# Rounding the turned tokens out of PSUM on ScalarE, and a down product moved ahead of batch 1's first up product

## The chip, the cores and the metric

The kernel runs on one core of a Trainium2 chip. The metric is the device time of one execution in microseconds, given as the median of several runs. A profiled execution has its own device time, and beside it a span, which is the time from the first to the last instruction that the profiler recorded on the core.

## The reference

The layer is a cross attention followed by a mixture-of-experts block, for 4 batches of 512 tokens of width 128. Cut to what matters:

```
x = x + xattn(layernorm(x), ctx, ctx, W_out, b_out)          # 77 keys per batch
xt = layernorm(x)                                            # "the normalized tokens"
probs = softmax(xt @ router_w.T);  gate = the 4 largest of 16 probs, else 0
routed = sum over 16 experts of down_e(gelu(up_e(xt)) * gate_e)
shared = sum over  2 experts of down_s(gelu(up_s(xt)))
out = x + shared + routed                                    # all in float32
```

The hidden width of an expert is 64, so that two experts make one chunk of 128 hidden rows. There are 9 chunks for each batch (chunk 0 of a batch is the shared pair, which takes no gate) and 36 chunks in all, numbered g = 0 to 35; g // 9 is the batch b, and g % 9 the chunk c in it.

## The kernel before

Everything is written by hand: each engine has its own program, and the engines wait for each other on semaphores. A token block of a batch is [128 partitions x 512]; j counts the four 128-token tiles in it. The work goes in a ring over g. In step g, TensorE issues the up product of chunk g into a PSUM bank, ScalarE applies the GELU to it (`act_r`, line 429), the vector engine multiplies it by the gates that lie in a PSUM bank `gb` (`gated_r`, line 642), and five steps later (LAG = 5) TensorE issues the down product of that chunk (line 756), which adds up in the PSUM bank `down`. Within a step the up product stands ahead of the down product of chunk g - 5. The up products use three banks in turn (`bank_a`, `up0`, `up1`), so that up(g) waits for the GELU of chunk g - 3.

Between these steps stand the stages of the next batch: the tables of step numbers at the head of the file (SCORES, HEAD, ATTN, X1, NORM, XNT, SPLIT, CHOOSE, EXPL, GATE, GATET and others) say at which g each engine does that stage. For batch b the normalized tokens (`xn2`, line 508) are turned by TensorE into `bank_b` (`transpose_xn`, line 701). For batch 0 the up product takes them as plain float32 from `xn_f`. For batches 1 to 3 an up product is made of three faster products in the rounded type float32r: tokens and weights are each split into a rounded part (`_hi`) and the remainder (`_lo`), and up = up_hi·xn_hi + up_hi·xn_lo + up_lo·xn_hi (lines 739 to 741).

The split of the tokens before: ScalarE copies `bank_b` into `xn_f` (line 377), the vector engine rounds `xn_f` to `xn_hi` (line 514), and then subtracts the two to get `xn_lo` (line 516):

```
dve.wait_ge(xnf_ready, upto(b))
nc.vector.tensor_copy(xn_hi[:, b, :], xn_f[:, b % 2, :]).then_inc(xnhi_ready, 1)
dve.wait_ge(xnhi_ready, b)
nc.vector.tensor_tensor(xn_lo[:, b, :], xn_f[:, b % 2, :], xn_hi[:, b, :].bitcast(f32), ALU.subtract)
```

The router runs on the vector engine behind the split (CHOOSE and GATE, lines 525 to 560): `lmax`, `below`, `dlog`, `top`, `left`, then with the exponentials `expl` from ScalarE (line 391) `chosen`, `esum`, `gnum`, `resum`, and last `gate_wide`, which TensorE turns into the bank `gb` (`spread_gates`, line 712). When a batch's nine down products are done, `finish` adds them to the tokens (`result`, line 576), and the next batch's first down product waits for that. The attention weights `prob` of the next batch (line 336) are turned into the same `bank_b` (`transpose_prob`, line 681).

Of the kernel before, what the change touches and what calls it, by code (L numbers as in the profile page):

```python
# [11 lines left out]
P = 128  # L12
# [16 lines left out]
LAG = 5  # L29
# [42 lines left out]
def upto(b):  # L72

    return b + 2
# [8 lines left out]
def xattn_moe_kernel(nc, first, xT0, weights, rest, pairs, upT, downT, out):  # L83
# [4 lines left out]
    with ctx:  # L88
# [68 lines left out]
        xn2 = sb("xn2", [P, B, J, D])  # L157
        xn_hi = sb("xn_hi", [P, B, S], f32r)
        xn_lo = sb("xn_lo", [P, B, S], f32r)
        xn_f = sb("xn_f", [P, 2, S])  # L160
        NSENT = 4
        lmax = sb("lmax", [P, B, J])
        below = sb("below", [P, B, J, N_ROUTED])
# [163 lines left out]
        @block.scalar  # L327
        def _(act):
            nc.scalar.preload_act_table(ACT.Exp)

            def softmax_exp(b):

                for i, share in enumerate(shares(b)):
                    act.wait_ge(nbias_ready, i + 1 if b == 0 else upto(b))
                    for j in share:
                        nc.scalar.activation(prob[:, b, j, :], tiles(score_ps[b][i], W_KEYS)[:, j, 0:KEYS], ACT.Exp,  # L336
                                             bias=nbias[:, b, j:j + 1], scale=rs1[:, b, j:j + 1],
                                             accum_out=den[:, b, j:j + 1]).then_inc(prob_tiles, 1)

            def copy_logits(b):  # L340

                for i, share in enumerate(shares(b)):
                    t = slice(share.start, share.stop)
                    nc.scalar.copy(tokens_wide(b)[:, t, 0:N_ROUTED],
                                   tiles(score_ps[b][i], W_KEYS)[:, t, KEYS:]).then_inc(xl_ready, 1)

            def means_of_tokens(b):

                act.wait_ge(ld_pair[b - 1], 16)
                for j in range(J):  # L350
                    nc.scalar.activation(waste[:, 0, j, :], tokens(b)[:, j, :], ACT.Copy, scale=-1.0 / D,
                                         accum_out=nmean[:, j:j + 1]).then_inc(nmean_tiles, 1)

            def squares_of_tokens(b):

                for j in range(J):
                    act.wait_ge(nmean_tiles, j + 1)
                    nc.scalar.activation(waste[:, 1, j, :], tokens(b)[:, j, :], ACT.Square, bias=nmean[:, j:j + 1],
                                         accum_out=ssq[:, j:j + 1]).then_inc(ssq_tiles, 1)

            def columns(share):
                return slice(share.start * P, share.stop * P)

            def copy_probT(b):
                share, i = shares(b)[-1], len(shares(b)) - 1
                act.wait_ge(probT_done, upto(b))
                nc.scalar.copy(probT[:, b, columns(share)],
                               turn_ps[b][i][0:KEYS, columns(share)]).then_inc(probT_ready, 1)

            def copy_xnT(b):  # L370
                if b == 2:
                    act.wait_ge(up_chunks, C)
                elif b > 2:
                    act.wait_ge(xnlo_ready, b - 2)
                for i, share in enumerate(shares(b)):
                    act.wait_ge(xnT_done, i + 1 if b == 0 else upto(b))
                    nc.scalar.copy(xn_f[:, b % 2, columns(share)],  # L377
                                   turn_ps[b][i][:, columns(share)]).then_inc(xnf_ready, 1)
                    if b == 0 and i == 0:
                        act.wait_ge(ld_up, 16)  # L380
                        up_high(0)
                        up_high(1)

            def up_high(third):

                part = slice(LOW_PARTS * third, LOW_PARTS * (third + 1))
                nc.scalar.copy(up_hi[:, part, :], up_f[:, part, :]).then_inc(uphi_ready, 1)

            def router_exp(b):
                act.wait_ge(dlog_ready, b + 1)  # L390
                nc.scalar.activation(expl[:, b, :, :], dlog[:, b, :, 0:N_ROUTED], ACT.Exp).then_inc(expl_ready, 1)

            softmax_exp(0)
            copy_logits(0)
            copy_probT(0)
            means_of_tokens(1)
            squares_of_tokens(1)
            act.wait_ge(kcrest_done, 1)
            nc.scalar.copy(kc_rest[:, :], rest_ps[:, 0:(B - 1) * W_KEYS]).then_inc(kcrest_ready, 1)
            copy_xnT(0)  # L400
            softmax_exp(1)
            copy_logits(1)
            router_exp(0)
            nc.scalar.preload_act_table(ACT.Gelu)
            for g in range(N_CHUNKS):
                if (b := stage_batch(g, PROBT_COPY)) is not None:
                    copy_probT(b)
                if g == UP_LAST[0]:
                    up_high(2)
                if (b := stage_batch(g, XNT)) is not None:  # L410
                    copy_xnT(b)
                if (b := stage_batch(g, EXPL)) is not None:
                    nc.scalar.preload_act_table(ACT.Exp)  # L413
                    if b == 1:
                        softmax_exp(2)
                        copy_logits(2)
                        router_exp(1)
                    else:
                        router_exp(b)
                        if b + 1 < B:  # L420
                            softmax_exp(b + 1)
                            copy_logits(b + 1)
                act.wait_ge(up_chunks, g + 1)
                if g >= N_ACT:
                    if (g - N_ACT) % C:
                        act.wait_ge(gated_chunks, GATED.index(g - N_ACT) + 1)
                    else:
                        wait_source_free(act, g - N_ACT)
                nc.scalar.activation(act_r[:, g % N_ACT, :], up_bank[g][:, :], ACT.Gelu).then_inc(act_chunks, 1)  # L429
            act.wait_ge(last_ready, 3)  # L430
            nc.scalar.dma_start(out[B - 1, :, 2, :], result[:, B - 1, 2, :]).then_inc(last_stored, 16)
# [3 lines left out]
        def _(dve):  # L435
# [72 lines left out]
                    nc.vector.tensor_scalar(xn2[:, b, j, :], x1[:, b, j, N_ROUTED:], mv2[:, b, j, 0:1], rs2[:, b, j:j + 1],  # L508
                                            ALU.subtract, ALU.mult).then_inc(xn2_tiles, 1)

            def split_xnT(b):

                dve.wait_ge(xnf_ready, upto(b))
                nc.vector.tensor_copy(xn_hi[:, b, :], xn_f[:, b % 2, :]).then_inc(xnhi_ready, 1)
                dve.wait_ge(xnhi_ready, b)
                nc.vector.tensor_tensor(xn_lo[:, b, :], xn_f[:, b % 2, :], xn_hi[:, b, :].bitcast(f32),  # L516
                                        ALU.subtract).then_inc(xnlo_ready, 1)

            def over_experts(v):
# [105 lines left out]
            for g in range(N_CHUNKS + LAG):  # L625
                if (b := finished_batch(g)) is not None:
                    finish(b)
                if (b := stage_batch(g, SPLIT)) is not None:
                    split_xnT(b)
                if (b := stage_batch(g, CHOOSE)) is not None:  # L630
                    router_logits(b)
                    router_top(b)
# [28 lines left out]
        def _(pe):  # L661
# [12 lines left out]
                    last.then_inc(scores_done, 1)  # L674

            def transpose_prob(b, i=0):
                if b:
                    pe.wait_ge(xnf_ready, upto(b - 1))
                for j in shares(b)[i]:
                    pe.wait_ge(prob_tiles, J * b + j + 1)  # L680
                    last = nc.tensor.transpose(turn_ps[b][i][0:KEYS, j * P:(j + 1) * P], prob[:, b, j, :], ident)
                last.then_inc(probT_done, 1)
# [34 lines left out]
            def up_half(g, i):  # L717

                pe.wait_ge(xnf_ready, i + 1)
                share = shares(0)[i]  # L720
                cols = slice(share.start * P, share.stop * P)
                return nc.tensor.matmul(up_bank[g][:, cols], up_f[:, g, :], xn_f[:, 0, cols], start=True, stop=True)

            def up(g):
                b, c = g // C, g % C
# [2 lines left out]
                if b == 0:  # L728
                    if g == 0:
                        up_half(g, 1).then_inc(up_chunks, 1)  # L730
                    else:
                        nc.tensor.matmul(up_bank[g][:, :], up_f[:, c, :], xn_f[:, 0, :], start=True,  # L732
                                         stop=True).then_inc(up_chunks, 1)
                    return
                if b == 1 and c % LOW_PARTS == 0:
# [8 lines left out]
            def down(g):  # L744
# [4 lines left out]
                    pe.wait_ge(out_ready, b)  # L749
                if c == 0 and b == B - 1:  # L750
                    pe.wait_ge(x1_tiles, J * B)
                    pe.wait_ge(xnf_ready, upto(B - 1))
                    pe.wait_ge(gated_chunks, (C - 1) * (B - 1))
                wait_source(pe, g)
                for j in range(J):
# [63 lines left out]
            for g in range(N_CHUNKS + LAG):  # L819
# [7 lines left out]
                    transpose_xn(b)  # L827
                if (b := stage_batch(g, GATET)) is not None:
                    spread_gates(b)
                if 0 < g < N_CHUNKS:  # L830
                    up(g)
                if g == GATE0:
                    spread_gates(0)
                if 0 <= g - LAG < N_CHUNKS:
                    if g == LAG:
                        pe.wait_ge(ld_down, 16)
                    down(g - LAG)
# [42 lines left out]
```

## Time and profile before

| | us |
|---|---|
| median of 3 runs | 90.37 (90.22 to 90.8) |
| the profiled execution's own time | 89.82 |
| its span | 88.0 |
| busy in the span: TensorE matmul (PE) | 83.1 |
| TensorE weight load (PEld) | 71.5 |
| vector engine (DVE) | 61.2 |
| ScalarE (ACT) | 47.5 |
| GpSimd (POOL) | 11.8 |

The span leaves out what lies around the recorded instructions: 89.82 - 88.0 = 1.82 us in this execution. In the rows of the trace PE is TensorE's matmul work and PEld its weight load, which overlaps the matmuls; DVE is the vector engine, ACT ScalarE, POOL GpSimd. Matmuls are pipelined and their ends are modelled, so one matmul's row reaches some 0.16 us into the next one's; the distance from start to start is what a matmul costs there. A float32 product is two passes, so four float32 matmuls in the code are eight in a row of the trace.

### The profile page before, as it was taken

How to read it: one execution, taken by the hardware profiler on the slowest of the kernel's cores; microseconds unless marked ns; L12 is line 12 of the kernel's file. 1: busy time of each engine (PE TensorE's matmuls, PEld its weight loads, DVE VectorE, ACT ScalarE, POOL GpSimd, SP SyncE). 2: the span in 40 equal slices, each digit the busy share in tenths (PEclk: the TensorE clock that was granted, in tenths of full speed). 3: DMA queues.
4: the chain of work that ended last, by engine and by line, in shares of the span. 5: the costliest groups of instructions: out<-in, count | busy, mean ns of one | idle time of the engine just before them, and what ended most of it. 6: DMA issues, size and time to landing. Idle time of an engine off the chain costs nothing.

```text
span 88.0 us, 1698 instructions
## 1 busy us (share of the span) xinstructions
PE 83.1 (94%) x578; PEld 71.5 (81%) x578; DVE 61.2 (70%) x237; ACT 47.5 (54%) x114; POOL 11.8 (13%) x29
## 2 busy tenths in 40 slices
PE   5999999999999699999999999999999999999980
PEld 5996787676766599997799999978999998799970
DVE  0286878978999998869779956899797334735040
ACT  5017788997338896222259995233599352252000
POOL 2072164000405000315000000050000000000000
PEclk9999999999999999999999999999999999999999
DMA  2999950000000000000300000003000000300003
GB/s 26 337 325 413 422 206 7 4 0 0 0 0 4 0 7 0 0 0 0 119 0 4 0 7 0 0 0 119 0 0 0 7 0 0 119 0 0 0 0 119
DMA packets 2167, 4.94 MB, mean 56 GB/s; under 512 B 240, under 2 KB 880, under 8 KB 2160
## 3 DMA queue, kind: packets, MB, share of 16 engines
q1 hardware_dynamic: 2016, 4.79, 15.0%
q8 instruction: 4, 0.07, 0.4%
q10 hardware_dynamic: 144, 0.07, 0.3%
q14 instruction: 3, 0.02, 0.1%
HBM read 3.80 MB, written 1.05 MB: 55 GB/s over the span
## 4 chain that ended last, share of the span: by engine, by line
PE 79%; DVE 15%; ACT 1%; issue 1%
PE down L756 26%; PE down L767 5%; PE up L739 4%; PE up L740 4%; PE up L741 4%; DVE gated_r L642 3%; PE gb L672 3%; PE bank_c L756 3%; PE bank_c L693 3%; DVE result L576 2%; PE bank_a L741 2%; PE bank_a L739 2%; PE bank_a L740 2%; PE bank_b L701 2%; PE gb L712 2%; PE gb L756 2%
## 5 line engine op out<-in xcount | busy, mean ns | idle before, releaser
L756 PEld LDWEIGHTS down<-down_f,gated_r 128*128 128x128 f32 x208 | 27.5, 191 | 3.3 <-issue 1.0
L756 PE MATMUL down<-down_f,gated_r 128*128 128x128 f32 x208 | 28.3, 274 | 0.0
L642 DVE TENSOR_TENSOR gated_r<-act_r,gb 128x512 f32<-128x512 f32 x32 | 21.5, 679 | 8.8 <-ACT act_r L429 8.3
L429 ACT ACTIVATE act_r<-up 128x512 f32<-128x512 f32 x23 | 13.4, 597 | 14.6 <-PE up L741 13.0
L429 ACT ACTIVATE act_r<-bank_a 128x512 f32<-128x512 f32 x12 | 7.2, 599 | 7.4 <-PE bank_a L741 6.5
L739 PE MATMUL up<-xn_hi,up_hi 128*128 128x512 f32 x18 | 8.6, 477 | 0.7 <-DVE xn_lo L516 0.7
L294 POOL TENSOR_TENSOR rs<-var,mhalf 128x4 f32<-128x4 f32 (+1 forms) x9 | 7.9, 873 | 0.8
L291 POOL TENSOR_SCALAR var<-mv 128x4 f32<-128x4 f32 (+1 forms) x9 | 1.8, 196 | 45.9 <-DVE mv L445 45.8
L741 PE MATMUL up<-xn_hi,up_lo 128*128 128x512 f32 x18 | 7.1, 394 | 0.0
L740 PE MATMUL up<-xn_lo,up_hi 128*128 128x512 f32 x18 | 7.1, 394 | 0.0
L767 PE MATMUL down<-warm 128*128 128x128 bf16 x55 | 5.4, 268 | 1.0 <-DVE warm L599 1.0
L767 PEld LDWEIGHTS down<-warm 128*128 128x128 bf16 x55 | 4.8, 125 | 1.0 <-DVE warm L599 1.0
L336 ACT ACTIVATE prob<-gb,nbias,rs 128x77 f32<-128x77 f32 x12 | 4.8, 411 | 0.5 <-DVE nbias L459 0.5
L508 DVE TENSOR_SCALAR xn<-x,mv,rs 128x128 f32<-128x128 f32 x16 | 4.5, 340 | 0.6 <-POOL rs L294 0.6
L732 PE MATMUL up<-xn_f,up_f 128*128 128x512 f32 x10 | 4.9, 592 | 0.0
L377 ACT COPY xn_f<-bank_b 128x512 f32<-128x512 f32 (+1 forms) x4 | 2.1, 533 | 4.6 <-PE bank_b L701 4.6
L756 PEld LDWEIGHTS down<-down_f,act_r 128*128 128x128 f32 x26 | 3.3, 191 | 1.5 <-DVE result L576 1.0
L739 PE MATMUL bank_a<-xn_hi,up_hi 128*128 128x512 f32 x9 | 4.3, 476 | 0.0
L739 PEld LDWEIGHTS up<-xn_hi,up_hi 128*128 128x128 f32 x18 | 3.5, 194 | 0.9 <-issue 0.9
L741 PEld LDWEIGHTS up<-xn_hi,up_lo 128*128 128x128 f32 x18 | 3.4, 188 | 0.8
L756 PE MATMUL down<-down_f,act_r 128*128 128x128 f32 x26 | 3.8, 283 | 0.2
L413 ACT ACT_TABLE_LOAD x3 | 3.8, 1283 | 0.1
(129 smaller groups left out, 151.0 us busy)
## 6 DMA issues: line engine op xcount, KB each, us to landing
pair_sb<-pairs_dram SPq DMA_DIRECT2D x3, 544.0 KB, 6.7
out_dram<-result SPq DMA_DIRECT2D x3, 256.0 KB, 2.0
up_f<-upT_dram SPq DMA_DIRECT2D x1, 576.0 KB, 5.9
down_f<-downT_dram SPq DMA_DIRECT2D x1, 576.0 KB, 7.7
first_sb<-first_dram SPq DMA_DIRECT2D x1, 334.5 KB, 3.1
xT_sb<-xT_dram SPq DMA_DIRECT2D x1, 256.0 KB, 3.3
weights_sb<-weights_dram SPq DMA_DIRECT2D x1, 200.5 KB, 3.3
rest_sb<-rest_dram SPq DMA_DIRECT2D x1, 139.5 KB, 4.1
```

Of the source, the lines that this page charges most:

```text
L294: nc.gpsimd.tensor_tensor(rs[:, b, t], var[:, b, t], mhalf[:, t], ALU.pow).then_inc(rs_sem, 1)
L336: nc.scalar.activation(prob[:, b, j, :], tiles(score_ps[b][i], W_KEYS)[:, j, 0:KEYS], ACT.Exp, bias=nbias[:, b, j:j + 1], scale=rs1[:, b, ...
L413: nc.scalar.preload_act_table(ACT.Exp)
L429: nc.scalar.activation(act_r[:, g % N_ACT, :], up_bank[g][:, :], ACT.Gelu).then_inc(act_chunks, 1)
L508: nc.vector.tensor_scalar(xn2[:, b, j, :], x1[:, b, j, N_ROUTED:], mv2[:, b, j, 0:1], rs2[:, b, j:j + 1], ALU.subtract, ALU.mult).then_inc ...
L642: nc.vector.tensor_tensor(gated_r[:, r % N_GATED, :], act_r[:, g % N_ACT, :], gb_ps[g // C % 2][:, :], ALU.mult).then_inc(gated_chunks, 1)
L732: nc.tensor.matmul(up_bank[g][:, :], up_f[:, c, :], xn_f[:, 0, :], start=True, stop=True).then_inc(up_chunks, 1)
L739: nc.tensor.matmul(up_bank[g][:, :], up_hi[:, c, :], xn_hi[:, b, :], start=True, stop=False)
L740: nc.tensor.matmul(up_bank[g][:, :], up_hi[:, c, :], xn_lo[:, b, :], start=False, stop=False)
L741: nc.tensor.matmul(up_bank[g][:, :], up_lo[:, c, :], xn_hi[:, b, :], start=False, stop=True).then_inc(up_chunks, 1)
L756: mm = nc.tensor.matmul(sum_ps(b, j), source(g)[:, j * P:(j + 1) * P], down_f[:, c, :], start=c == 0 and (b == B - 1 or j == 0), stop=c == ...
L767: nc.tensor.matmul(down_ps[:, 0:P], warm[:, :], warm[:, :], start=True, stop=True)
```

## The change

Three things are changed. For batches 1 to 3 ScalarE no longer copies `bank_b` to `xn_f`; it writes the rounded `xn_hi` straight from the bank (`round_xnT`). The vector engine no longer rounds; it subtracts `xn_hi` from `bank_b` itself (`low_xnT`), so that the bank is held until that subtraction is done, and `transpose_prob` of batches 2 and 3 and the last batch's first down product now wait for `xnlo_ready` where they waited for `xnf_ready`. In step g = 9 (C = 9, the first chunk of batch 1) down(4) is issued ahead of up(9) instead of behind it.

```diff
-            def copy_xnT(b):
-                if b == 2:
-                    act.wait_ge(up_chunks, C)
-                elif b > 2:
-                    act.wait_ge(xnlo_ready, b - 2)
-                for i, share in enumerate(shares(b)):
-                    act.wait_ge(xnT_done, i + 1 if b == 0 else upto(b))
-                    nc.scalar.copy(xn_f[:, b % 2, columns(share)],
-                                   turn_ps[b][i][:, columns(share)]).then_inc(xnf_ready, 1)
-                    if b == 0 and i == 0:
+            def copy_first_xnT():
+                for i, share in enumerate(shares(0)):
+                    act.wait_ge(xnT_done, i + 1)
+                    nc.scalar.copy(xn_f[:, columns(share)], turn_ps[0][i][:, columns(share)]).then_inc(xnf_ready, 1)
+                    if i == 0:
                         act.wait_ge(ld_up, 16)
                         up_high(0)
                         up_high(1)
+
+            def round_xnT(b):
+
+                act.wait_ge(xnT_done, upto(b))
+                nc.scalar.copy(xn_hi[:, b, :], turn_ps[b][0][:, :]).then_inc(xnhi_ready, 1)
...
-            def split_xnT(b):
-
-                dve.wait_ge(xnf_ready, upto(b))
-                nc.vector.tensor_copy(xn_hi[:, b, :], xn_f[:, b % 2, :]).then_inc(xnhi_ready, 1)
+            def low_xnT(b):
+
                 dve.wait_ge(xnhi_ready, b)
-                nc.vector.tensor_tensor(xn_lo[:, b, :], xn_f[:, b % 2, :], xn_hi[:, b, :].bitcast(f32),
+                nc.vector.tensor_tensor(xn_lo[:, b, :], turn_ps[b][0][:, :], xn_hi[:, b, :].bitcast(f32),
                                         ALU.subtract).then_inc(xnlo_ready, 1)
...
             def transpose_prob(b, i=0):
-                if b:
-                    pe.wait_ge(xnf_ready, upto(b - 1))
+                if b == 1:
+                    pe.wait_ge(xnf_ready, len(shares(0)))
+                elif b:
+                    pe.wait_ge(xnlo_ready, b - 1)
...
                     pe.wait_ge(x1_tiles, J * B)
-                    pe.wait_ge(xnf_ready, upto(B - 1))
+                    pe.wait_ge(xnlo_ready, B - 1)
...
+                if g == C:
+                    down(g - LAG)
                 if 0 < g < N_CHUNKS:
                     up(g)
                 if g == GATE0:
                     spread_gates(0)
-                if 0 <= g - LAG < N_CHUNKS:
+                if 0 <= g - LAG < N_CHUNKS and g != C:
```

On TensorE the order changes in one place, step 9. The difference of its instructions there (rows with + are new, with - gone; what a row waits for stands behind it):

```order
 L756 MATMUL down<-down_f,gated_r 128x128 [waits gated_chunks]
 L756 MATMUL down<-down_f,gated_r 128x128 x3
+L756 MATMUL down<-down_f,gated_r 128x128 [waits gated_chunks]
+L756 MATMUL down<-down_f,gated_r 128x128 x3
 L739 MATMUL up<-xn_hi,up_hi 128x512 [waits xnlo_ready,uplo_ready,act_chunks]
 L740 MATMUL up<-xn_lo,up_hi 128x512
 L741 MATMUL up<-xn_hi,up_lo 128x512
-L756 MATMUL down<-down_f,gated_r 128x128 [waits gated_chunks]
-L756 MATMUL down<-down_f,gated_r 128x128 x3
-L681 MATMUL bank_b<-weights_sb,prob 77x128 [waits prob_tiles,xnf_ready]
+L681 MATMUL bank_b<-weights_sb,prob 77x128 [waits prob_tiles,xnlo_ready]
 L681 MATMUL bank_b<-weights_sb,prob 77x128 [waits prob_tiles] x3
```

The down product of chunk 4 moved from behind the three products of up(9) to ahead of them, next to the down product of chunk 3, and the turning of batch 2's attention weights follows up(9) directly.

On the vector engine the split of batch 1 and what stands around it, before:

```order
L451 TENSOR_REDUCE nmax<-gb 128x4 [waits scores_done]
L459 TENSOR_TENSOR nbias<-nmax,rs 128x4 [waits rs1_ready,nmax_ready]
L514 CAST xn_hi<-xn_f 128x512 [waits xnf_ready]
L516 TENSOR_TENSOR xn_lo<-xn_f,xn_hi 128x512 [waits xnhi_ready]
L525 TENSOR_REDUCE lmax<-x 128x4 [waits x1_tiles]
L530 TENSOR_TENSOR below<-x,lmax 128x64 [waits rs2_ready,lmax_ready]
```

and after:

```order
L451 TENSOR_REDUCE nmax<-gb 128x4 [waits scores_done]
L459 TENSOR_TENSOR nbias<-nmax,rs 128x4 [waits rs1_ready,nmax_ready]
L514 TENSOR_TENSOR xn_lo<-bank_b,xn_hi 128x512 [waits xnhi_ready]
L523 TENSOR_REDUCE lmax<-x 128x4 [waits x1_tiles]
L528 TENSOR_TENSOR below<-x,lmax 128x64 [waits rs2_ready,lmax_ready]
```

The rounding is gone from this engine, and the subtraction, now out of `bank_b`, moved up into its place; the lines behind it have numbers that are lower by two.

## Rows read from the trace of the kernel before

**Rows 1.** The page's head: span, and busy time of each engine.

```profile
span 88.0 us, 1698 instructions
...
PE 83.1 (94%) x578; PEld 71.5 (81%) x578; DVE 61.2 (70%) x237; ACT 47.5 (54%) x114; POOL 11.8 (13%) x29
```

**Rows 2.** Windows: length, then busy time of PE, PEld, DVE, ACT, POOL; clock.

```profile
29.00:30.30 1.30, 0.56 (x6) 0.40 (x5) 1.23 (x5) 1.21 (x7) 0.00 (x0) 1.00 0.00 0
30.30:41.00 10.70, 10.70 (x80) 10.07 (x80) 9.12 (x45) 5.88 (x14) 1.61 (x4) 1.00 0.01 2
44.00:58.00 14.00, 14.00 (x101) 12.92 (x100) 10.90 (x44) 9.85 (x22) 0.12 (x1) 1.00 0.01 2
```

**Rows 3.** Timeline of PE, 28 to 35 us: start, length, instruction, [idle before].

```profile
28.48 1.05 PE L756 MATMUL down<-down_f,gated_r 128*128 128x128 f32 x8
30.27 0.47 PE L739 MATMUL up<-xn_hi,up_hi 128*128 128x512 f32 x1 [0.74 <-DVE xn_lo L516]
...
31.04 1.05 PE L756 MATMUL down<-down_f,gated_r 128*128 128x128 f32 x8
31.93 0.60 PE L681 MATMUL bank_b<-weights_sb,prob 128*77 128x128 f32 x4
32.29 0.48 PE L739 MATMUL bank_a<-xn_hi,up_hi 128*128 128x512 f32 x1
...
33.06 1.05 PE L756 MATMUL down<-down_f,gated_r 128*128 128x128 f32 x8
33.95 0.60 PE L712 MATMUL gb<-weights_sb,gate_wide 128*128 128x128 f32 x4
34.31 0.48 PE L739 MATMUL up<-xn_hi,up_hi 128*128 128x512 f32 x1
```

**Rows 4.** Timeline of DVE, 25 to 35 us.

```profile
25.56 0.68 DVE L642 TENSOR_TENSOR gated_r<-act_r,gb 128x512 f32<-128x512 f32 x1
...
28.98 0.42 DVE L514 CAST xn_hi<-xn_f 128x512 fp32r<-128x512 f32 x1
29.43 0.69 DVE L516 TENSOR_TENSOR xn_lo<-xn_f,xn_hi 128x512 fp32r<-128x512 f32 x1
30.04 0.21 DVE L525 TENSOR_REDUCE lmax<-x 128x4 f32<-128x64 f32 x1
...
32.45 0.21 DVE L552 TENSOR_REDUCE esum<-expl 128x4 f32<-128x64 f32 x1
...
32.98 0.69 DVE L560 TENSOR_TENSOR gate_wide<-gnum,resum 128x512 f32<-128x512 f32 x1
33.59 0.68 DVE L642 TENSOR_TENSOR gated_r<-act_r,gb 128x512 f32<-128x512 f32 x1
34.64 0.69 DVE L642 TENSOR_TENSOR gated_r<-act_r,gb 128x512 f32<-128x512 f32 x1 [0.37 <-ACT act_r L429]
```

**Rows 5.** Timeline of ACT, 26 to 36 us.

```profile
26.06 0.59 ACT L377 COPY xn_f<-bank_b 128x512 f32<-128x512 f32 x1 [1.40 <-PE bank_b L701]
...
30.59 0.20 ACT L336 ACTIVATION_READ_ACCUMULATOR prob<-gb,nbias,rs 128x1 f32 x1
...
30.81 0.26 ACT L391 ACTIVATE expl<-dlog 128x64 f32<-128x64 f32 x1
...
32.37 1.08 ACT L429 ACTIVATE act_r<-up 128x512 f32<-128x512 f32 x2
...
35.28 0.60 ACT L429 ACTIVATE act_r<-up 128x512 f32<-128x512 f32 x1 [0.86 <-PE up L741]
```

**Rows 6.** Groups by line: busy us, mean ns of one, then idle before.

```profile
L642 DVE TENSOR_TENSOR gated_r<-act_r,gb 128x512 f32<-128x512 f32 x32 | 21.5, 679 | 8.8 <-ACT act_r L429 8.3 <-PE gb L712 0.5
L387 ACT CAST up_hi<-up_f 128x384 fp32r<-128x384 f32 x3 | 1.4, 513 | 0.0
```

**Rows 7.** Timeline of DVE, 38 to 42 us.

```profile
38.05 0.64 DVE L485 SCALAR_TENSOR_TENSOR x<-bank_c,rden,pair_sb 128x144 f32<-128x144 f32 x2 [1.00 <-PE bank_b L693]
...
41.21 0.69 DVE L576 TENSOR_TENSOR result<-down,x 128x512 f32<-128x512 f32 x1 [0.21 <-PE down L756]
```

More of the change, by code:

```diff
@@ L159, in xattn_moe_kernel @@
         xn_lo = sb("xn_lo", [P, B, S], f32r)
-        xn_f = sb("xn_f", [P, 2, S])
+        xn_f = sb("xn_f", [P, S])
         NSENT = 4
@@ L399, in _ @@
             nc.scalar.copy(kc_rest[:, :], rest_ps[:, 0:(B - 1) * W_KEYS]).then_inc(kcrest_ready, 1)
-            copy_xnT(0)
+            copy_first_xnT()
             softmax_exp(1)
@@ L410, in _ @@
                 if (b := stage_batch(g, XNT)) is not None:
-                    copy_xnT(b)
+                    round_xnT(b)
                 if (b := stage_batch(g, EXPL)) is not None:
@@ L628, in _ @@
                 if (b := stage_batch(g, SPLIT)) is not None:
-                    split_xnT(b)
+                    low_xnT(b)
                 if (b := stage_batch(g, CHOOSE)) is not None:
@@ L721, in up_half @@
                 cols = slice(share.start * P, share.stop * P)
-                return nc.tensor.matmul(up_bank[g][:, cols], up_f[:, g, :], xn_f[:, 0, cols], start=True, stop=True)
+                return nc.tensor.matmul(up_bank[g][:, cols], up_f[:, g, :], xn_f[:, cols], start=True, stop=True)
             def up(g):
@@ L731, in up @@
                     else:
-                        nc.tensor.matmul(up_bank[g][:, :], up_f[:, c, :], xn_f[:, 0, :], start=True,
+                        nc.tensor.matmul(up_bank[g][:, :], up_f[:, c, :], xn_f[:, :], start=True,
                                          stop=True).then_inc(up_chunks, 1)
```

## The prediction

> **What bounds the kernel now.** I read the page's head first: TensorE is busy for 83.1 of the 88.0 us of the span, the vector engine for 61.2, ScalarE for 47.5 [rows 1]. So the question for any edit is what it does to TensorE's idle time. The windows then tell where that idle time lies: from 30.30 us on TensorE is busy for the whole of the long stretches (10.70 of 10.70, 14.00 of 14.00), while from 29.00 to 30.30 it has 0.56 of 1.30 [rows 2]. That hole is the first thing the change touches, and the timeline of TensorE names it: up(9), the first up product of batch 1, starts at 30.27 after an idle time of 0.74 that ended with the vector engine's `xn_lo` [rows 3]. The reader should count it by starts, since ends are modelled. The eight passes of down(3) start at 28.48; a down product followed by something else takes 0.89 from start to start (31.04 to 31.93, and again 33.06 to 33.95), so TensorE was free at 28.48 + 0.89 = 29.37, and lost 30.27 - 29.37 = 0.90 us.
>
> Next comes the vector engine's timeline over the same time [rows 4]. It runs without a gap from the split to the gates: rounding at 28.98, subtraction at 29.43, the router from 30.04, `gate_wide` from 32.98 to 33.67, and only at 34.64 a wait (0.37). TensorE takes `gate_wide` up at 33.95 [rows 3]. How long a signal takes from the one engine to the other shows at the hole itself: the subtraction ends at 29.43 + 0.69 = 30.12 and up(9) starts at 30.27, 0.15 later. So the gates could have been taken up at 33.67 + 0.15 = 33.82, and they were, at 33.95, hardly late: only 0.13 us lies between. That small number decides this case.
>
> **The change part by part.** *The down product ahead of up(9)* fills the hole. down(4) needs the gated chunk 4, done at 25.56 + 0.68 = 26.24, three microseconds before its new place at 29.37, so it doesn't wait. It hands on to up(9) at 29.37 + 0.89 = 30.26 at the latest. By then `xn_lo` must be there. Up(9) therefore starts where it started before (30.27), nothing behind it on ScalarE is delayed, and the down product that used to follow it (31.04 to 31.93) is gone from there: TensorE reaches the turning of batch 2's attention weights (line 681) at about 31.03 instead of 31.93, 0.90 us early.
>
> *The rounding on ScalarE* costs nothing there: the instruction takes the place of the copy, same bank, same 512 columns. The copy took 0.59 [rows 5]. A rounding out of PSUM isn't in the trace; the nearest row is the rounding of weights, 0.513 us for 384 columns out of SBUF [rows 6], so I take 0.59 and allow 0.5 to 0.7. It ends near 26.65, and its reader on the vector engine comes at 28.98, so 2.3 us cover it.
>
> *The rounding that is gone from the vector engine* lets the subtraction start at 28.98 instead of 29.43, and moves all that follows 0.45 us up: the rounding held 0.42 plus the 0.03 until the subtraction had its signal [rows 4].
>
> *The subtraction out of PSUM* isn't in the trace either. The nearest row is the gate product, the same shape with one operand in PSUM and one in SBUF: 679 ns on the mean of 32, against 0.69 for the subtraction from SBUF [rows 4, 6]. I take 0.69, no change, with bounds of 0.65 and 0.80. Then `xn_lo` is there at 28.98 + 0.69 + 0.15 = 29.82, and up(9) isn't held. The Trainium skill speaks against this exchange (page "VectorE: DVE Perf Modes", section "The TRN2 errata"): its table gives a vector instruction that reads PSUM a fixed part of 120 cycles against 58 out of SBUF, at 0.96 GHz an estimate of 0.065 us more, and its rules advise copying out of PSUM first where several operations follow. By that the vector engine would gain 0.45 - 0.07 = 0.38 instead of 0.45; the 679 ns of the gate products speak for the trace's value, and the sum goes by it.
>
> *The new waits.* Turning batch 2's weights now waits for `xn_lo` of batch 1 (29.82) instead of the copy; TensorE comes at 31.03, so it is met by 1.2 us. It also needs the last tile of `prob`, whose accumulator is read until 30.59 + 0.20 = 30.79 [rows 5], with the signal 30.94: met, but by 0.1 us. For batches 2 and 3 the split lies far ahead of its users, in stretches where TensorE is busy throughout [rows 2]; those two roundings that are saved are worth nothing, because no one waits for the vector engine there.
>
> *What is late next.* From 31.03 on TensorE goes on at its own pace: 0.36 for the turning (31.93 to 32.29), 0.77 for up(10) (32.29 to 33.06), 0.89 for down(5), as before [rows 3]. It would reach the gates (line 712) at 31.03 + 2.02 = 33.05. But `gate_wide` now ends at 33.67 - 0.45 = 33.22, and with the signal it can start at 33.37. So the hole at up(9) comes back as a smaller one of 0.32 us here. Start of line 712: 33.37 instead of 33.95. **Gain: 0.58 us**, which is the 0.45 of the rounding plus the 0.13 that was spare.
>
> Can the vector engine use its 0.45? Between split and gates its waits outside itself are for ScalarE: the exponentials end at 30.81 + 0.26 = 31.07, and `esum`, which reads them, comes at 32.45 - 0.45 = 32.00. Met. Does anything behind give the 0.58 back? up(11) then starts at 34.31 - 0.58 = 33.73 and needs the bank of chunk 8, whose GELU is the first of the pair at 32.37, done by 32.97 (the table load holds ScalarE until then, and that doesn't move): met by 0.76. Behind that both helpers wait for TensorE: ScalarE 0.86 at 35.28 [rows 5], the vector engine 1.00 at 38.05, and 0.21 at the first `result`, 41.21 [rows 7]. They follow it when it comes earlier, and so do the short holes at the batch boundaries, which stay as they are.
>
> So the span goes from 88.0 to 87.42, and the profiled execution's time from 89.82 to 89.24. That execution was 0.55 below the median of the three runs; the gain is a shift by a fixed time, so against the median of 90.37 I predict **89.79 us**.
>
> **The rivals.**
>
> *The whole hole is won.* If the gates come earlier than I work out, TensorE doesn't stop at line 712, and the gain is the 0.90 of the hole: 89.47 against the median. For it: the hole is real and down(4) is ready. Against it: `gate_wide` would have to end by 33.05 - 0.15 = 32.90, another 0.32 us earlier, on an engine without a gap in that stretch [rows 4]. It would take a signal or instructions that are faster than any shown. Chance 0.14.
>
> *Nothing but the spare 0.13 is won.* The gates stay where they were, because the vector engine doesn't gain: the subtraction out of PSUM takes the 0.45 that the rounding gave (1.14 us instead of 0.69), or an operation between has another wait that I don't see. Then line 712 starts at 33.82, and the time is 90.24. Against it: 32 gate products out of PSUM at 679 ns [rows 6]. Chance 0.18.
>
> *Slower: the two readings of `bank_b` cost the vector engine more than the rounding saved.* Before, PSUM was read once by ScalarE and the rest came from SBUF. If the subtraction takes longer than 0.69 + 0.45 + 0.13 = 1.27 us, the gates are later than TensorE came for them before, and each further microsecond delays it by one. To be over 1% slower it would need 1.27 + 0.90 = 2.17 us, and then the time would be 91.27 or more. No row of a 512-column vector instruction is near it. Chance 0.05, with what I haven't thought of.
>
> *My forecast*, the hole moved to the gates and made smaller, has the remaining 0.63.
>
> **How the numbers follow.** 1% of the time, 0.90 us, is about what a measurement of this kernel can tell from no change; the three runs spread over 0.58. The forecast alone reaches from 89.45 to 90.15: the bounds of the subtraction move it by 0.04 down and 0.11 up, the signal's 0.15 by some 0.05, and a median of few runs by 0.2 to 0.25. The range takes in most of the two rivals beside it (89.47 and 90.24), from 89.3 to 90.45. Faster by over 1% means under 89.47: half of the first rival, and a tenth to a sixth of the forecast by the spread of runs, 0.17. Slower by over 1%: 0.05. Within 1%: 0.78.
>
> **What would show each step.** In the profile after, down(3) and down(4) stand back to back from 28.48, and up(9) starts within 0.1 of 30.27 with no idle time that ends with `xn_lo`. The vector engine's subtraction starts near 28.98 and takes 0.65 to 0.8. `gate_wide` starts near 32.53. TensorE shows an idle time of 0.2 to 0.4 ahead of line 712, which starts near 33.37, and the later stages are shifted by 0.5 to 0.6 with the same holes at the batch boundaries. Wrong would be: a line 712 that starts at 33.05 or without a wait (the first rival), one at 33.8 (the second), a long subtraction (the third), or a new idle time of TensorE behind 34 us, which I exclude from the waits of the helpers in the rows above.

## The result and the profile after

Over 22 runs of each, the changed kernel takes 89.66 us at the median against 90.02 for the kernel before; the ratio is 0.995, with a 95% interval of 0.9926 to 0.9975, so 0.45 us faster (0.22 to 0.67); the two medians lie 0.36 apart. The profiled execution has a span of 87.5 us, where the one before had 88.0.

Two executions of one and the same kernel here differ by up to 1.2 us (the 22 runs of the kernel before go from 89.63 to 90.83), more than the effects that are looked for. In the traces such differences lie in the first 28 us for a large part, ahead of the place where TensorE's order changes. So beside the timed ratio this text uses a **stretch** inside one trace: from the start of down(3) to the first `result` of the last batch. Before it is 84.92 - 28.48 = 56.44 us: 28.48 stands in [rows 3], 84.92 is the start of line 581's first instruction:

```profile
84.92 0.29 DVE L581 TENSOR_TENSOR result<-bank_c,x 128x128 f32<-128x128 f32 x1 [3.37 <-PE bank_c L756]
```

The head of the page after, and then its windows (length, busy time of PE, PEld, DVE, ACT, POOL, clock), which answer to [rows 1, 2]:

```profile
span 87.5 us, 1693 instructions
...
PE 83.2 (95%) x578; PEld 71.7 (82%) x578; DVE 59.9 (68%) x234; ACT 47.4 (54%) x114; POOL 11.8 (14%) x29
```

```profile
29.00:30.30 1.30, 1.30 (x14) 1.30 (x13) 1.20 (x6) 1.03 (x5) 0.00 (x0) 1.00 0.00 0
30.30:41.00 10.70, 10.58 (x76) 9.65 (x75) 9.10 (x45) 6.05 (x14) 2.06 (x4) 1.00 0.01 2
44.00:58.00 14.00, 14.00 (x103) 13.09 (x102) 10.76 (x43) 9.63 (x22) 0.57 (x2) 1.00 0.01 2
```

The hole of 0.74 in the window from 29.00 to 30.30 is gone; the window behind it, which was full, now has one of 0.12 (by modelled ends, so it is smaller than by starts). TensorE's timeline after shows where:

```profile
28.65 1.95 PE L756 MATMUL down<-down_f,gated_r 128*128 128x128 f32 x16
30.35 0.47 PE L739 MATMUL up<-xn_hi,up_hi 128*128 128x512 f32 x1
...
31.13 0.60 PE L681 MATMUL bank_b<-weights_sb,prob 128*77 128x128 f32 x4
31.48 0.48 PE L739 MATMUL bank_a<-xn_hi,up_hi 128*128 128x512 f32 x1
...
32.26 1.05 PE L756 MATMUL down<-down_f,gated_r 128*128 128x128 f32 x8
33.44 0.66 PE L712 MATMUL gb<-weights_sb,gate_wide 128*128 128x128 f32 x4
33.85 0.47 PE L739 MATMUL up<-xn_hi,up_hi 128*128 128x512 f32 x1
```

The vector engine's row after that ends the stretch:

```profile
84.40 0.29 DVE L579 TENSOR_TENSOR result<-bank_c,x 128x128 f32<-128x128 f32 x1 [3.37 <-PE bank_c L756]
```

This execution ran 0.17 us late from the start (down(3) at 28.65 instead of 28.48), so rows are compared behind down(3). Down(3) and down(4) stand back to back, up(9) starts 1.70 behind down(3) where it was 1.79, with no idle time. A down product takes 0.89 from start to start when a product like line 712 follows [rows 3], so without a wait line 712 would start at 32.26 + 0.89 = 33.15; it starts at 33.44, 0.29 later. That is the new hole. Line 712 comes 4.79 behind down(3) where it came 5.47 behind it: 0.68 earlier. Behind the hole line 712 takes 0.41 to the next up product instead of 0.36 [rows 3], so up(11) is 0.63 earlier. The stretch is 84.40 - 28.65 = 55.75, shorter by 0.69.

The timelines of the vector engine and then of ScalarE after, which answer to [rows 4, 5]:

```profile
29.15 0.68 DVE L514 TENSOR_TENSOR xn_lo<-bank_b,xn_hi 128x512 fp32r<-128x512 f32 x1
...
32.69 0.69 DVE L558 TENSOR_TENSOR gate_wide<-gnum,resum 128x512 f32<-128x512 f32 x1
...
34.62 0.69 DVE L640 TENSOR_TENSOR gated_r<-act_r,gb 128x512 f32<-128x512 f32 x1 [0.64 <-ACT act_r L429]
```

```profile
26.24 0.59 ACT L382 CAST xn_hi<-bank_b 128x512 fp32r<-128x512 f32 x1 [1.40 <-PE bank_b L701]
...
32.54 1.09 ACT L429 ACTIVATE act_r<-up 128x512 f32<-128x512 f32 x2
```

The subtraction out of PSUM takes 0.68 (0.69 out of SBUF before), the rounding on ScalarE 0.59 like the copy. `gate_wide` ends at 32.69 + 0.69 = 33.38, and line 712 starts 0.06 later: the hole ends with the gates. Behind it the vector engine waits 0.64 at 34.62 where it waited 0.37; its time there is worth nothing.

### The profile page after: what moved, and what is told of

Same layout as the page of the kernel before. It is cut to its first block, busy times and chain, and to the rows that moved or that the text cites. A ratio compares the mean times of both kernels' runs of the same rounds, so it can differ in the third digit from the quotient of the medians.

```text
span 87.5 us, 1693 instructions
## 1 busy us (share of the span) xinstructions
PE 83.2 (95%) x578; PEld 71.7 (82%) x578; DVE 59.9 (68%) x234; ACT 47.4 (54%) x114; POOL 11.8 (14%) x29
## 3 DMA queue, kind: packets, MB, share of 16 engines
q1 hardware_dynamic: 2016, 4.79, 14.8%
## 4 chain that ended last, share of the span: by engine, by line
PE 76%; DVE 18%; ACT 1%; issue 1%; DVEq 0%
PE down L756 24%; PE down L767 5%; DVE gated_r L640 4%; PE up L739 4%; PE up L741 4%; PE up L740 4%; PE gb L670 3%; PE bank_c L756 3%; PE bank_c L693 3%; DVE result L574 2%; PE gb L712 2%; PE bank_b L701 2%; PE bank_a L741 2%; PE bank_a L740 2%; PE bank_a L739 2%; PE bank_b L756 2%
## 5 line engine op out<-in xcount | busy, mean ns | idle before, releaser
L382 ACT CAST xn_hi<-bank_b 128x512 fp32r<-128x512 f32 x3 | 1.8, 586 | 4.3 <-PE bank_b L701 4.3
```

## The experiments

The theory: TensorE sets the end, and in this part of the program what counts is when `gate_wide` is ready. Filling the hole alone, or freeing the vector engine alone, then gives a part; more comes only if the gates are made earlier. The main rival: the hole ahead of up(9) is the whole gain, and the order of TensorE's work is what earned it. The stretches:

| kernel | down(3) starts | last batch's first result | stretch | against before | timed ratio (95% interval) |
|---|---|---|---|---|---|
| before | 28.48 | 84.92 | 56.44 | | |
| the change | 28.65 | 84.40 | 55.75 | -0.69 | 0.995 (0.9926 to 0.9975) |
| order alone | 28.29 | 84.56 | 56.27 | -0.17 | 0.9985 (0.9946 to 1.0024) |
| rounding alone | 28.66 | 84.56 | 55.90 | -0.54 | 0.9979 (0.9937 to 1.0021) |
| change, gates first | 28.36 | 83.76 | 55.40 | -1.04 | 0.9898 (0.9832 to 0.9964) |
| change, gates behind up(11) | 29.42 | 84.97 | 55.55 | -0.89 | 0.9934 (0.9893 to 0.9975) |
| rounding, batches 2 and 3 | 29.44 | 85.80 | 56.36 | -0.08 | 0.9986 (0.995 to 1.0023) |
| order and gates first | 28.65 | 84.44 | 55.79 | -0.65 | 0.9929 (0.9887 to 0.9971) |
| batch boundaries too | 29.43 | 83.81 | 54.38 | -2.06 | 0.9767 (0.9715 to 0.9819) |
| all gates first | 28.82 | 82.81 | 53.99 | -2.45 | 0.9727 (0.9675 to 0.9778) |

Small effects are read from the stretch of one trace each; the timed ratio, with intervals of about 0.25% to 0.65% to each side, tells the larger ones apart only. Each ratio is against the runs of the kernel before in the same series. How well a stretch repeats shows in its later part: from the up product behind batch 2's gates to the last batch's first result (50.97 to 84.92 in the kernel before, 33.95 us) the first eight kernels of the table take 33.93 to 33.96, though batch 3's rounding is moved in five of them. So differences of 0.05 can be read.

**The order alone.** The kernel before with

```diff
+                if g == C:
+                    down(g - LAG)
                 if 0 < g < N_CHUNKS:
                     up(g)
...
-                if 0 <= g - LAG < N_CHUNKS:
+                if 0 <= g - LAG < N_CHUNKS and g != C:
```

> The kernel before with down(4) ahead of up(9), and the split left as it was. Measured inside one trace from the start of down(3) to the last batch's first result (56.44 us before, 55.75 after the whole change). Theory (the gates decide): up(9) starts without idle time, but gate_wide isn't earlier, so TensorE stops ahead of line 712 for 0.6 to 0.7 us, and the stretch is shorter by the spare time alone, 0.1 to 0.25 us: 56.2 to 56.35. Rival (filling the hole is the gain): shorter by 0.7 to 0.9, no stop at line 712. Second rival (order alone does harm): longer than 56.44.

TensorE's timeline of this kernel:

```profile
28.29 1.95 PE L756 MATMUL down<-down_f,gated_r 128*128 128x128 f32 x16
30.07 0.47 PE L739 MATMUL up<-xn_hi,up_hi 128*128 128x512 f32 x1
...
31.98 1.05 PE L756 MATMUL down<-down_f,gated_r 128*128 128x128 f32 x8
33.53 0.66 PE L712 MATMUL gb<-weights_sb,gate_wide 128*128 128x128 f32 x4 [0.50 <-DVE gate_wide L560]
```

The hole ahead of up(9) is filled without any help from ScalarE, but for some 0.08 (up(9) starts 1.78 behind down(3), and 1.70 behind it after the whole change), and comes back ahead of line 712: 33.53 - (31.98 + 0.89) = 0.66 us, and the row names `gate_wide` as what ended it. The stretch is shorter by 0.17 and not by 0.7 to 0.9. The rival falls: filling the hole isn't the gain.

**The rounding alone.** The changed kernel with down(4) back behind up(9) (the edit above, undone).

> The changed kernel with down(4) back behind up(9). Theory: xn_lo comes 0.45 us earlier, so does up(9), TensorE's idle time ahead of it falls from 0.90 (by starts) to 0.45, gates come 0.45 earlier too and are there when TensorE comes; stretch shorter by 0.45: 56.0. Rival (the order makes the gain, the vector engine's time is worth nothing): 56.4.

TensorE's timeline of this kernel:

```profile
28.66 1.05 PE L756 MATMUL down<-down_f,gated_r 128*128 128x128 f32 x8
29.98 0.47 PE L739 MATMUL up<-xn_hi,up_hi 128*128 128x512 f32 x1 [0.27 <-DVE xn_lo L514]
...
33.67 0.60 PE L712 MATMUL gb<-weights_sb,gate_wide 128*128 128x128 f32 x4
```

and the vector engine's:

```profile
32.69 0.69 DVE L558 TENSOR_TENSOR gate_wide<-gnum,resum 128x512 f32<-128x512 f32 x1
```

Up(9) still waits, but starts 29.98 - 28.66 = 1.32 behind down(3) instead of 1.79, and line 712 comes 5.01 behind down(3) with no wait, 0.46 earlier than before. `gate_wide` ends at 33.38, 0.29 ahead of it, so here the gain comes through up(9)'s wait for the subtraction and not through the gates. The stretch is shorter by 0.54 where 0.45 was expected (0.07 of the rest has its place below). So most of the gain is the rounding's; the order adds 0.15 to it.

**The gates first.** The changed kernel with one number changed, so that the vector engine makes batch 1's gates ahead of the gate product of chunk 7:

```diff
-GATE = (8, 16, 26)
+GATE = (7, 16, 26)
```

> The changed kernel with the gate stage of batch 1 one step earlier on the vector engine, so that gate_wide is made ahead of the gate product of chunk 7 (0.6 us earlier). Theory: TensorE's idle time ahead of line 712 goes (0.3 us after the change), and the stretch is 55.75 - 0.3 = 55.45, the whole 0.9 to 1.0 below the kernel before. Rival (something else than gate_wide holds line 712, or the gain is given back behind it): 55.7 to 55.8.

TensorE's timeline of this kernel,

```profile
28.36 1.95 PE L756 MATMUL down<-down_f,gated_r 128*128 128x128 f32 x16
...
31.98 1.05 PE L756 MATMUL down<-down_f,gated_r 128*128 128x128 f32 x8
32.87 0.60 PE L712 MATMUL gb<-weights_sb,gate_wide 128*128 128x128 f32 x4
```

and the vector engine's:

```profile
31.92 0.69 DVE L558 TENSOR_TENSOR gate_wide<-gnum,resum 128x512 f32<-128x512 f32 x1
```

Line 712 follows its down product by 0.89, without a wait; `gate_wide` ends at 32.61, 0.26 ahead of it. The stretch is 55.40, 0.35 below the change's. The remaining hole was the gates', and nothing behind it gives the time back.

**The gates' turning behind up(11).** The same hole, filled from TensorE's side with the vector engine's program untouched:

```diff
-                if (b := stage_batch(g, GATET)) is not None:
+                if (b := stage_batch(g, GATET)) is not None and b > 1:
                     spread_gates(b)
...
+                if g == GATET[0]:
+                    spread_gates(1)
```

The added lines stand behind `up(g)`.

> The changed kernel with the turning of batch 1's gates issued behind up(11) instead of ahead of it; the vector engine's program is untouched. Theory: up(11) fills the idle time ahead of line 712, and the stretch is 55.75 - 0.3 = 55.45, if the GELU of chunk 8, which frees up(11)'s bank, is done in time (it ends about 0.1 us before TensorE comes); 55.55 if it is late by a little. Rival (what holds there is not the wait for the gates): 55.75.

TensorE's timeline of this kernel:

```profile
33.04 1.05 PE L756 MATMUL down<-down_f,gated_r 128*128 128x128 f32 x8
33.96 0.50 PE L739 MATMUL up<-xn_hi,up_hi 128*128 128x512 f32 x1
```

The stretch is 55.55, the second of the two values expected. Up(11) starts 33.96 - 33.04 = 0.92 behind its down product in this trace, where an up product that waits for nothing follows one by 0.81 (after the change, up(9) starts 28.65 + 0.89 + 0.81 = 30.35), so 0.1 is left there. That the GELU of chunk 8 holds it is what was expected, but no row names it.

**The rounding for batches 2 and 3 alone.** The kernel before, with the new split where b > 1 and the old one for batch 1:

```diff
+                if b > 1:
+                    act.wait_ge(xnT_done, upto(b))
+                    nc.scalar.copy(xn_hi[:, b, :], turn_ps[b][0][:, :]).then_inc(xnhi_ready, 1)
+                    return
...
+                src = xn_f[:, b % 2, :] if b == 1 else turn_ps[b][0][:, :]
```

> The kernel before with ScalarE's rounding and the subtraction out of PSUM for batches 2 and 3 alone; batch 1 and the order as before. Theory (no one waits for the vector engine's time there): the stretch from down(3)'s start to the last batch's first result stays at 56.4 to 56.5. Rival (each rounding that is saved is worth something): up to 0.45 shorter for each, 55.6 to 56.3.

The stretch is 56.36, 0.04 under what was expected, and far from 0.45 for each rounding. The 0.08 has a place: in the kernel before, the turning of batch 2's gates (line 712) starts 50.56 - 50.10 = 0.46 behind the turning of the weights, and takes 0.41 to the next up product; here it is 0.44 and 0.36. TensorE's and the vector engine's timeline of the kernel before:

```profile
50.10 0.60 PE L681 MATMUL bank_b<-weights_sb,prob 128*77 128x128 f32 x4
50.56 0.66 PE L712 MATMUL gb<-weights_sb,gate_wide 128*128 128x128 f32 x4
50.97 0.48 PE L739 MATMUL bank_a<-xn_hi,up_hi 128*128 128x512 f32 x1
...
51.75 1.05 PE L756 MATMUL down<-down_f,gated_r 128*128 128x128 f32 x8
52.55 0.48 PE L739 MATMUL up<-xn_hi,up_hi 128*128 128x512 f32 x1
```

```profile
49.81 0.69 DVE L560 TENSOR_TENSOR gate_wide<-gnum,resum 128x512 f32<-128x512 f32 x1
```

and of this kernel, in which the lines have numbers that are higher by two to four:

```profile
51.05 0.60 PE L685 MATMUL bank_b<-weights_sb,prob 128*77 128x128 f32 x4
51.49 0.60 PE L716 MATMUL gb<-weights_sb,gate_wide 128*128 128x128 f32 x4
51.85 0.48 PE L743 MATMUL bank_a<-xn_hi,up_hi 128*128 128x512 f32 x1
```

```profile
50.24 0.69 DVE L562 TENSOR_TENSOR gate_wide<-gnum,resum 128x512 f32<-128x512 f32 x1
```

Before, `gate_wide` ends at 50.50, 0.06 ahead of line 712, as at the hole after the change; here it ends 0.56 ahead. So the gates of batch 2, too, were just late before, and cost 0.07 us in all.

**The order and the gates first, without ScalarE's rounding.** The order alone, with `GATE = (7, 16, 26)`.

> The kernel before with down(4) ahead of up(9) and the gate stage of batch 1 ahead of chunk 7's gate product, the rounding left on the vector engine. Theory (what counts is only when gate_wide is ready): gate_wide comes 0.6 earlier than with the order alone, line 712 starts 4.6 to 4.7 us behind down(3)'s start instead of 5.24, and the stretch is 55.5 to 55.65, better than the whole change (55.75) without any rounding on ScalarE. Rival (the rounding on ScalarE has a worth of its own): 55.8 or more.

This missed by 0.14: line 712 starts 33.43 - 28.65 = 4.78 behind down(3), not 4.6 to 4.7, and the stretch is 55.79. `gate_wide` came only 0.46 earlier than with the order alone (4.03 against 4.49 behind down(3)), although a gate product that takes 0.59 from start to start was moved out of its way. The vector engine's timeline says why, of this kernel and then of the kernel before:

```profile
31.80 0.16 DVE L544 MATCH_REPLACE8 left<-top,dlog 128x20 f32<-128x20 f32 x1
32.00 0.23 DVE L549 TENSOR_TENSOR chosen<-left,dlog 128x64 f32<-128x64 f32 x1
```

```profile
31.64 0.16 DVE L544 MATCH_REPLACE8 left<-top,dlog 128x20 f32<-128x20 f32 x1
31.72 0.68 DVE L642 TENSOR_TENSOR gated_r<-act_r,gb 128x512 f32<-128x512 f32 x1
```

`chosen` reads what the instruction ahead of it writes, and starts 0.20 behind it; in the kernel before, the gate product, which doesn't read it, started 0.08 behind the same instruction. The gate product had covered a wait of 0.12. By its number the run lies between the theory's 55.65 and the rival's 55.8, and next to the rival. Line 712 decides for the theory: it starts 4.78 behind down(3), after the whole change 4.79, and the stretches are 55.79 and 55.75, so without any rounding on ScalarE this kernel has the stretch of the whole change. Beyond making the gates early no worth of the rounding shows.

**The batch boundaries.** The kernel with the gates first, and up(15) and up(24) issued ahead of the next batch's first down product and of the turning of the tokens:

```diff
+                if g in XNT[1:]:
+                    down(g - 1 - LAG)
+                    transpose_xn(stage_batch(g, XNT))
...
-                if 0 <= g - LAG < N_CHUNKS and g != C:
+                if 0 <= g - LAG < N_CHUNKS and g != C and g + 1 not in XNT[1:]:
```

The added lines stand behind `up(g)`, and `transpose_xn` of batches 2 and 3 is gone from its old place.

> The changed kernel with the gates of batch 1 made first, and at the ends of batches 0 and 1 the next up product (15, 24) issued ahead of the next batch's first down product and of the turning of the tokens. Theory (the holes at the batch boundaries are waits of the same kind, about 0.72 us each by starts, and TensorE has an up product ready to fill each): stretch 55.40 - 1.4 = 54.0, up to 54.3 if a little of each stays. Rival (the holes come from the vector engine's chain and only move to the next down product): 55.1 to 55.4.

The stretch falls to 54.38, by 1.02 and not by 1.4. The holes are gone: from the start of the last product of up(14) to down(10) it takes 2.28 us, and from that of up(23) to down(19) 2.27, where the kernel with only the gates first takes 2.97 both times. But TensorE being earlier, it ran into the gates again, this time those of batch 2 (and a little at batch 3's). TensorE's timeline:

```profile
49.38 0.60 PE L681 MATMUL bank_b<-weights_sb,prob 128*77 128x128 f32 x4
50.03 0.66 PE L712 MATMUL gb<-weights_sb,gate_wide 128*128 128x128 f32 x4
50.44 0.48 PE L739 MATMUL bank_a<-xn_hi,up_hi 128*128 128x512 f32 x1
```

and on the vector engine of the same kernel

```profile
49.28 0.69 DVE L558 TENSOR_TENSOR gate_wide<-gnum,resum 128x512 f32<-128x512 f32 x1
```

0.65 from line 681 to line 712 instead of 0.44, and `gate_wide` ends at 49.97, 0.06 ahead of it.

**All gates first.** That kernel with `GATE = (7, 15, 25)`.

> The batch-boundary kernel with the gate stages of batches 2 and 3 one step earlier too, each ahead of one gate product. In the batch-boundary kernel the stretch was 54.38 us instead of 54.0, and TensorE had new idle time ahead of line 712 for batch 2 (0.21 us, and 0.05 behind it) and batch 3 (0.07 and 0.05). Theory (the same wait again: TensorE, being earlier, runs into the gates): both go, stretch 54.0. Rival (the 0.4 us went elsewhere, to ScalarE's table loads or the GELUs): 54.3 to 54.4.

TensorE's timeline of this kernel at batch 2's gates:

```profile
48.75 0.60 PE L681 MATMUL bank_b<-weights_sb,prob 128*77 128x128 f32 x4
49.19 0.60 PE L712 MATMUL gb<-weights_sb,gate_wide 128*128 128x128 f32 x4
49.54 0.48 PE L739 MATMUL bank_a<-xn_hi,up_hi 128*128 128x512 f32 x1
```

The wait is gone, and the stretch is 53.99. This kernel beats both: its stretch is 1.76 below the change's, and it takes 87.85 us at the median, 0.9727 of the kernel before in the same series (0.9675 to 0.9778).

## Why the prediction came out as it did

*The hole ahead of up(9) moves to the gates and gets smaller*: right, and the experiments show it from both sides. A new hole of 0.29 was measured ahead of line 712, 0.32 was forecast. The order alone moves the hole there in large part (0.66), the gates made earlier remove it (gates first). That 0.29 is so near 0.32 is partly luck, for two errors offset each other. The prediction takes 0.89 for the down product ahead of up(9), from rows in which a product of another kind follows; an up product follows a down product by 0.80 (51.75 to 52.55 in the kernel before). So the hole was some 0.98 and not 0.90, and TensorE came to the gates 33.15 - 28.65 = 4.50 behind down(3), not 33.05 - 28.48 = 4.57. The gates were taken up earlier too, 4.79 behind down(3) and not 33.37 - 28.48 = 4.89, for the reason below. So the rival by which the whole hole is won needed one more edit that this change didn't have.

*The rounding is worth 0.45 at the gates*: right. `gate_wide` ends 33.38 - 28.65 = 4.73 behind down(3) where it ended 33.67 - 28.48 = 5.19, and line 712 starts 0.45 earlier than with the order alone (4.79 against 5.24).

*The subtraction out of PSUM and the rounding on ScalarE cost what the nearest rows said*: right, 0.68 for 0.69 and 0.59 for 0.59. The fixed part that the Trainium skill adds for PSUM ("VectorE: DVE Perf Modes", section "The TRN2 errata", an estimate of 0.065 us) doesn't show: this pair of runs has 0.69 out of SBUF and 0.68 with one operand in PSUM, and the measurement decides. The rivals that rested on a dear subtraction (the spare time alone, and slower) had nothing under them.

*The spare time, 0.13*: the term that was mis-sized. It rested on a signal of 0.15 us from the vector engine to TensorE, taken from up(9). At line 712 the signal takes 0.06 (33.38 to 33.44, and with the order alone 33.47 to 33.53), so 33.95 - 33.67 - 0.06 = 0.22 was spare, and the order alone, which wins just that, measured 0.17 with the next term taken off. Why the signal is shorter there than at up(9) no run shows.

*Two small terms were missing.* Line 712 takes 0.05 longer to the next product when TensorE waited ahead of it (0.41 for 0.36). And "those two roundings that are saved are worth nothing" was wrong by 0.07: batch 2's gates were late by that much in the kernel before, though the window looked full [rows 2], since a hole under 0.16 us vanishes under modelled ends. Together: 0.45 + 0.22 - 0.05 + 0.07 = 0.69, which is the stretch's gain; the forecast said 0.58.

*Nothing behind gives it back*: right. The gain at up(11), 0.63, and the 0.07 of batch 2 are still there at the last batch's first result.

*The time*: 89.66 lies 0.13 under the 89.79 that was forecast, but the kernel before is itself 90.02 over 22 runs, not the 90.37 of the first three. From 90.02 the forecast gain of 0.58 would have given 89.44, so that the time came out so near 89.79 is luck in part: three runs had put the start 0.35 too high. The timed gain is 0.45 us (0.22 to 0.67); 0.58 lies inside that interval, and the trace's 0.69 just past its end.

## What to carry to other kernels

A hole that is filled moves the engine forward to its next wait, and the gain is the distance to that, not the length of the hole: before counting it, ask for each producer that the engine meets next how much spare time there was. Here the spare time at the gates was 0.2 us, and nearly the whole hole was had when the gates were made earlier, by one number in a table (1.04 with the 0.07 of batch 2), and most of it when TensorE took them up one product later (0.89). A stage that another engine waits for belongs ahead of bulk work whose reader comes steps later; and waits of some 0.1 us can hide in a window that reads as full, so count them from start to start.

## What the runs showed that was not expected

The spread between executions has a place in these traces. In the first microseconds TensorE runs dummy matmuls on zeros (line 767). Eight of them take 0.61 us in the kernel before, and 1.06 in the kernel with the gates' turning behind up(11), the same instructions in the same place. TensorE's timeline of the kernel before, and then of the other:

```profile
4.38 0.61 PE L767 MATMUL down<-warm 128*128 128x128 bf16 x8
4.98 0.65 PE L672 MATMUL bank_a<-weights_sb,xT_sb 128*128 128x93 f32 x4
...
5.92 0.32 PE L781 MATMUL bank_c<-weights_sb 128*128 128x16 f32 x2
```

```profile
4.52 1.06 PE L767 MATMUL down<-warm 128*128 128x128 bf16 x8
5.37 1.10 PE L670 MATMUL bank_a<-weights_sb,xT_sb 128*128 128x93 f32 x4
...
6.86 0.32 PE L781 MATMUL bank_c<-weights_sb 128*128 128x16 f32 x2
```

The four float32 passes behind them take 0.65 in the one and 1.10 in the other. At line 781 the second trace is 0.94 late, and the same 0.94 lies between the two starts of down(3), 28.48 and 29.42. The granted clock's row is 1.00 for both throughout, the higher of the two levels, so the profile doesn't say why; across the ten traces down(3) starts anywhere from 28.29 to 29.44. That is 1.15 us of difference, nearly as much as the runs of one kernel differ (1.2), and nothing that the edits touch comes before these first microseconds. There is one trace of each kernel, so that the runs of one kernel differ by the same cause is likely and not shown.
